# Attention in 64x32 TensorE tiles, with values in two banks, stacked net inputs and six exponential buffers

## The edit

All products of attention and all side work use tiles of 64 rows (contraction) by 32 columns. Each score step is 8 matmuls of 512 columns instead of 2; the two row halves write to different banks. The values' product splits the 128 keys into two halves, with a PSUM bank each in slot 2, and the eviction adds the two banks. Scores have two slots instead of three, and run three steps ahead; the exponentials have six buffers instead of four. The second net's product with the high weights takes the high and low inputs side by side (512 columns). Each side piece comes in two phases, in which the row halves swap banks, and a piece waits until the piece before has ended. VectorE adds the two halves of each side bank as it reads it.

```diff
-HIDDEN_KTS, OUT_KTS, PROJECTION_KT, BEFORE_PROJECTION = [0, 2, 4, 6, 8, 10, 13, 14], [0, 2, 4, 6, 8, 10, 12, 14], 11, 6
-FIRST_HIDDEN_KTS = [4, 6, 7, 9, 10, 12, 13, 14]
+HIDDEN_AT, FIRST_HIDDEN_AT, PROJECTION_AT, BEFORE_PROJECTION = [0, 7, 14, 26], [5, 12, 19, 26], 21, 6
+OUT_AT, OUT_PIECES = 1, 3 * HB // 2
+RING, AHEAD = 6, 3
 NORM_UNITS, Y_UNITS = [3, 5, 7, 9], {11: 0, 13: 1, 15: 2}
-O_ROWS = [list(range(DK + 1)) + [DK] * (ROW - DK - 1), [DK] * DK + list(range(DK))]
+SUM_ROW, FIRST_COLUMN = [DK, DK - 1], [0, -DK]
...
+class Turns:
+
+
+    def __init__(self, eng, sem):
+        self.eng, self.sem, self.n = eng, sem, 0
+
+    def given(self, instruction):
+        self.n += 1
+        return instruction.then_inc(self.sem, 1)
+
+    def taken(self):
+        if self.n:
+            self.eng.wait_ge(self.sem, self.n)
...
+            ring = [p_sb[:, i, :] for i in range(4)] + [area[:, 0:SLOT], area[:, 3 * SLOT:4 * SLOT]]
+            o_banks, side = slot[2], slot[3]
...
-                        if n % 2 == 0:
-
-                            act.wait_ge(pv_done, UNITS2 * TILES * b + n // 2 + 1)
-                        act.activation(p_sb[:, n % 4, :], slot[n % 3][:, :], ACT.Exp, scale=0.25 / GROW ** 2).then_inc(exp_done, 1)
+                        if n % 2 == 0 and UNITS2 * TILES * b + n // 2 > 0:
+
+                            act.wait_ge(pv_done, UNITS2 * TILES * b + n // 2 + 3 - RING // 2)
+                        act.activation(ring[n % RING], slot[n % 2][:, :], ACT.Exp, scale=0.25 / GROW ** 2).then_inc(exp_done, 1)
...
-                    dve.stream_shuffle(o_sb[:, n % 2, :], o_bank, O_ROWS[n % 2]).then_inc(o_read, 1)
+                    dve.tensor_reduce(o_sb[:, n % 2, :], o_banks[:, :].rearrange("p (k n) -> p n k", k=2), AX.X, ALU.add).then_inc(o_read, 1)
...
+                def hidden_read(b, i, d):
+                    n = HB * (HALVES * b + i) + 2 * d
+                    dve.wait_ge(hid2_made, n + 2)
+                    for z in range(2):
+                        both = side[:, z * CHUNK:(z + 1) * CHUNK].rearrange("p (k n) -> p n k", k=2)
+                        dve.tensor_reduce(hid_one[:, z, :], both, AX.X, ALU.add).then_inc(hid2_read, 1)
+                    dve.wait_ge(hid2_read, n + 2)
...
+                def hidden_part(b, i, d, phase, pieces, last):
+
                     tok = slice(HALF_TOK * i, HALF_TOK * (i + 1))
-                    for n, (w, src) in enumerate(((w1_hi, xt_hi), (w1_hi, xt_lo), (w1_lo, xt_hi))):
-                        for f in range(2):
-                            mm = narrow(bank, w[:, f, k * P:(k + 1) * P], src[:, f, tok], n + f == 0, n == 2 and f == 1)
-                    mm.then_inc(hid2_made, 1)
-
-                def second_out_part(b, i, k):
+                    if phase == 0 and pieces[0] == (0, 0):
+                        hidden_free(b, i, d)
+                    else:
+                        turns.taken()
+                    for low, f in pieces:
+                        for r in range(2):
+                            z = r ^ phase
+                            for j in range(P // ROW):
+                                at = (2 * d + z) * P + ROW * j
+                                out_ = side[ROW * j:ROW * (j + 1), z * CHUNK:(z + 1) * CHUNK]
+                                if low:
+                                    mm = pe.matmul(out_[:, 0:HALF_TOK], w1_lo[rows_of(r), f, at:at + ROW], xt_hi[rows_of(r), f, tok],
+                                                   start=False, stop=(phase == 1), skip_group_check=True)
+                                else:
+                                    mm = pe.matmul(out_, w1_hi[rows_of(r), f, at:at + ROW], xt_parts[rows_of(r), :, f, tok],
+                                                   start=(f == 0 and phase == 0), stop=(phase == 1), skip_group_check=True)
+                    if phase == 1 and last:
+                        mm.then_inc(hid2_made, 2)
+                    else:
+                        turns.given(mm)
...
+                        pe.wait_ge(exp_done, UNITS2 * STEPS * b + n - 1 + 3)
+                        pair = GH // 2 * g + n % 2
+                        for r in range(2):
+                            rows_ = slice(HALF * r, HALF * r + ROWS)
+                            for j in range(P // ROW):
+                                at = kt * P + ROW * j
+                                mm = pe.matmul(slot[n % 2][ROW * j:ROW * (j + 1), r * CHUNK:(r + 1) * CHUNK], k_st[rows_, pair, at:at + ROW],
+                                               q_st[rows_, pair, c_ * CHUNK:(c_ + 1) * CHUNK], start=True, stop=True, skip_group_check=True)
+                        mm.then_inc(scores_made, 1)
+
+                    def values(unit, kt):
+
+                        a, g, c_ = PAIRED_UNITS[unit]
+                        u = UNITS2 * b + unit
+                        if kt == 0:
+                            pe.wait_ge(o_read, u + 1)
+                            if unit == 0:
                                 pe.wait_ge(ff_read, CHUNKS * b + 1)
-                            for k in range(2):
-                                pair, rows_ = GH // 2 * g + n % 2, slice(HALF * k, HALF * k + ROWS)
-                                mm = pe.matmul(slot[at % 3][:, k * CHUNK:(k + 1) * CHUNK], k_st[rows_, pair, kt * P:(kt + 1) * P],
-                                               q_st[rows_, pair, c_ * CHUNK:(c_ + 1) * CHUNK], start=True, stop=True)
-                            mm.then_inc(scores_made, 1)
-
-                    scores(0, 0)
-                    for unit, (a, g, c_) in enumerate(PAIRED_UNITS):
-                        u = UNITS2 * b + unit
-                        net_kts = OUT_KTS if unit % 2 else HIDDEN_KTS if unit else FIRST_HIDDEN_KTS
+                        pe.wait_ge(exp_done, STEPS * u + 2 * kt + 2 + 3)
+                        for r in range(2):
+                            for j in range(GH):
+                                n = STEPS * unit + 2 * kt + j // 2
+                                at = (DK + 1) * (GH * g + j) + FIRST_COLUMN[g]
+                                mm = pe.matmul(o_banks[ROW * j:ROW * (j + 1), r * CHUNK:(r + 1) * CHUNK], v_flat[rows_of(r), a, kt, at:at + ROW],
+                                               ring[n % RING][rows_of(r), (j % 2) * CHUNK:(j % 2 + 1) * CHUNK],
+                                               start=(kt == 0), stop=(kt == TILES - 1), skip_group_check=True)
+                        mm.then_inc(pv_done, 1)
+
+                    def side_piece(unit, half):
+
+                        i = unit // 2
+                        if unit % 2:
+                            phase, k = divmod(half - OUT_AT, OUT_PIECES)
+                            if phase in (0, 1):
+                                pieces = [(0, k)] if k < HB else [(1, 2 * (k - HB)), (1, 2 * (k - HB) + 1)]
+                                second_out_part(b, i, phase, pieces, k == OUT_PIECES - 1)
+                            return
+                        for d, at in enumerate(HIDDEN_AT if unit else FIRST_HIDDEN_AT):
+                            if d < HB // 2 - 1 and at <= half < at + 6:
+                                phase, k = divmod(half - at, 3)
+                                hidden_part(b, i, d, phase, ([(0, 0)], [(0, 1)], [(1, 0), (1, 1)])[k], k == 2)
+                            if d == HB // 2 - 1 and at <= half < at + 4:
+                                phase, k = divmod(half - at, 2)
+                                hidden_part(b, i, d, phase, [(0, k), (1, k)], k == 1)
+                        if unit > 0 and PROJECTION_AT <= half < PROJECTION_AT + 4:
+                            phase, t = divmod(half - PROJECTION_AT, 2)
+                            projection_part(b, unit - 1, t, phase)
+
+                    for n in range(AHEAD):
+                        scores(n)
+                    for unit in range(UNITS2):
                         for kt in range(TILES):
-
-                            if kt + 1 < TILES:
-                                scores(unit, kt + 1)
-                            elif unit + 1 < UNITS2:
-                                scores(unit + 1, 0)
-                            if kt in net_kts:
-                                (second_out_part if unit % 2 else second_hidden)(b, unit // 2, net_kts.index(kt))
-                            if kt == PROJECTION_KT and unit > 0 and unit % 2 == 0:
-                                out_projection(b, unit - 1)
+                            n = STEPS * unit + 2 * kt
+                            if n + AHEAD < UNITS2 * STEPS:
+                                scores(n + AHEAD)
+                            side_piece(unit, 2 * kt)
+                            if kt > 0:
+                                values(unit, kt)
+                            if n + AHEAD + 1 < UNITS2 * STEPS:
+                                scores(n + AHEAD + 1)
                             if kt == 0:
-
-                                pe.wait_ge(o_read, u + 1)
```

(137 more changed lines are left out.)

29 lines of the change are left out of this document (12 added, 17 removed).

## What the kernel has to compute

```python
def mha(xin, ...):                       # B=4, S=2048, 8 heads of 16
    q, k, v = (xin @ w.T + b for each)
    a = softmax(q @ k.T / sqrt(16)); return (a @ v) @ wo.T + bo
def attn(xn):
    x1 = layernorm(xn[..., :128] + mha(xn[..., :128], first weights))
    xs = holt(xn)                        # exponential smoothing along the sequence
    x2 = layernorm(xs[..., :128] + mha(xs[..., :128], second weights))
    y = concatenate([x1, x2])
    return layernorm(y + relu(y @ w_ff1.T + b_ff1) @ w_ff2.T + b_ff2)
def ffn(xn):                             # the "second net", 256 -> 1024 -> 256
    return relu(xn @ W1 + b1) @ W2 + b2
xn = layernorm(x)
out = x + attn(xn) + ffn(xn)
```

## Baseline

| | us | |
|---|---|---|
| measured time | 2521.16 | median of three |
| span of the profiled execution | 2517.1 | that execution, first to last instruction |
| TensorE matmul busy | 2449.2 | 97% |
| ScalarE busy | 2181.0 | 87% |
| VectorE busy | 1342.0 | 53% |
| TensorE weight loads busy | 963.6 | 38%, beside the matmuls |

### Its profile

How to read it: one execution, slowest core, us unless ns; L and a number is a source line. 1 busy time by engine, 2 the same in 40 slices (tenths; PEclk the granted TensorE clock), 3 DMA queues, 4 the chain that set the end, 5 groups by cost and what they waited for, 6 DMA issues and landing times.

```text
span 2517.1 us, 66734 instructions
## 1 busy us (share of the span) xinstructions
PE 2449.2 (97%) x29057; PEld 963.6 (38%) x29057; DVE 1342.0 (53%) x3059; ACT 2181.0 (87%) x2419; POOL 382.6 (15%) x375
## 2 busy tenths in 40 slices
PE   6899999999999999999999999999999999999995
PEld 4233333336633333334653333333564333333354
DVE  5344445557734445555774444444676444455576
ACT  5899999986499999997569999999657999999952
POOL 1200110003510020000440002000063000100053
PEclk9999999999999999999999999999999999999998
DMA  8100220006110030000610003000151001200001
GB/s 222 56 19 18 46 41 12 6 6 129 51 44 18 19 61 10 10 6 6 145 60 19 18 18 62 10 10 6 58 93 52 10 10 30 42 10 10 6 30 44
DMA packets 49677, 95.96 MB, mean 38 GB/s; under 512 B 7888, under 2 KB 32464, under 8 KB 48992
## 3 DMA queue, kind: packets, MB, share of 16 engines
q1 hardware_dynamic: 42880, 76.92, 11.2%
q0 software_dynamic: 6496, 14.69, 3.7%
HBM read 57.45 MB, written 34.08 MB: 36 GB/s over the span
## 4 chain that ended last, share of the span: by engine, by line
PE 92%; ACT 3%; DVE 2%; DMA 1%; POOL 1%; issue 1%; SPq 0%; DVEq 0%; ACTq 0%; POOLq 0%
PE slot L1492 37%; PE slot L1466 22%; PE slot L1252 17%; PE slot L1525 5%; PE slot L1541 5%; PE slot L1370 2%; ACT p_sb L744 1%; POOL p_sb L618 1%; PE slot L1379 1%; PE slot L1317 1%; PE slot L1361 1%; PE slot L1355 1%; PE slot L1334 1%; ACT area L759 1%; ACT p_sb L760 1%
## 5 line engine op out<-in xcount | busy, mean ns | idle before, releaser
L744 ACT ACTIVATE p_sb<-slot 128x1024 f32<-128x1024 f32 x2048 | 1902.2, 1029 | 61.6 <-PE slot L1466 61.6
L1492 PE MATMUL slot<-p_sb,v_sb 128*17 128x512 f32 x8192 | 1068.0, 595 | 6.4 <-ACT p_sb L744 6.0
L1466 PE MATMUL slot<-q_st,k_st 50*128 50x512 f16 x4096 | 621.5, 382 | 6.1 <-ACT p_sb L744 3.2
L1466 PEld LDWEIGHTS slot<-q_st,k_st 50*128 50x128 f16 x4096 | 117.1, 94 | 875.0 <-ACT p_sb L744 870.7
L923 DVE SCALAR_TENSOR_TENSOR second<-slot,second 128x256 f32<-128x256 f32 x64 | 27.2, 425 | 594.0 <-PE slot L1252 594.0
L1492 PEld LDWEIGHTS slot<-p_sb,v_sb 128*17 128x17 f32 x8192 | 181.7, 96 | 222.9 <-ACT p_sb L744 205.3
L911 DVE TENSOR_SCALAR hid_one<-slot,b_grown 128x256 f32<-128x256 f32 x256 | 123.9, 484 | 235.4 <-PE slot L1252 234.6
L1252 PE MATMUL slot<-w_parts,hid_parts 128*32 128x256 f16 x6144 | 214.9, 274 | 0.0
L1252 PE MATMUL slot<-xt_parts,w_parts 128*32 128x256 f16 x6144 | 214.8, 274 | 0.0
L1252 PEld LDWEIGHTS slot<-w_parts,hid_parts 128*32 128x32 f16 x6144 | 141.4, 96 | 110.0 <-issue 108.6
L1252 PEld LDWEIGHTS slot<-xt_parts,w_parts 128*32 128x32 f16 x6144 | 141.1, 96 | 110.3 <-issue 108.6
(11 more groups left out here) (117 smaller groups left out, 1734.9 us busy)
## 6 DMA issues: line engine op xcount, KB each, us to landing
part_dram<-p_sb SPq DMA_DIRECT2D x16, 1024.0 KB, 4.1
xn<-x SPq DMA_DIRECT2D x16, 512.0 KB, 4.9
second<-x SPq DMA_DIRECT2D x32, 256.0 KB, 3.1
ffn_dram<-second SPq DMA_DIRECT2D x32, 256.0 KB, 2.0
area<-ffn_dram SPq DMA_DIRECT2D x16, 512.0 KB, 5.3
out<-area SPq DMA_DIRECT2D x15, 512.0 KB, 3.3
k_st<-part_dram SPq DMA_DIRECT2D x24, 256.0 KB, 11.6
k_st<-part_dram POOLq DMA_DIRECT2D x48, 128.0 KB, 3.9
```

Source lines behind the costliest of these rows:

```text
L744: act.activation(p_sb[:, n % 4, :], slot[n % 3][:, :], ACT.Exp, scale=0.25 / GROW ** 2).then_inc(exp_done, 1)
L1466: mm = pe.matmul(slot[at % 3][:, k * CHUNK:(k + 1) * CHUNK], k_st[rows_, pair, kt * P:(kt + 1) * P], q_st[rows_, pair, c_ * CHUNK:(c_ + 1) ...
L1492: mm = pe.matmul(o_bank[ROW * j:ROW * j + DK + 1, :], v_sb[:, a, kt, GH * g + j, :], p_sb[:, n % 4, (j % 2) * CHUNK:(j % 2 + 1) * CHUNK], ...
```

## On the chip

Change in run time: +2.2%.

The kernel takes 2,574.28 us after the change (2,569.71 to 2,583.91), against 2,521.16 before: ratio 1.0217, with a 95% interval of 1.0197 to 1.0237. It is slower by 53 us.

What follows compares the result with a forecast made beforehand. With TensorE dropping under ScalarE, the prediction took ScalarE's 2,048 exponentials at 0.928 us as the floor: 2,521 - 45 (faster pace) + 20 (two-slot chain, pieces, longer reads) = 2,496 us, range 2,466 to 2,560.

Steps and rivals of the forecast that it cites:

- the longer eviction: Attention's values: VectorE's eviction gets longer; counted only within the shared 0.04 us per four exponentials, 20 us in all.
- two other effects: Pieces with 16 short matmuls may exceed 0.22 us, and VectorE's side bank reads are longer; inside the shared 20 us.
- the pace that was forecast: ScalarE in attention: 0.928 us per exponential, plus the loss of 0.04 us per four exponentials.
- Two engines equally loaded before: Attention stage: TensorE's average 1.85 us per key tile against 1.86 for ScalarE's two exponentials.
- Loss at changes of tile shape, 0.1 to 0.25 us per key tile: TensorE in attention: time the change can give back per key tile, dropping TensorE under ScalarE.
- The floor of 0.928 us per exponential: ScalarE: all 2,048 exponentials at 0.928 instead of 0.950 us, saving 45 us, to 2,476 us.
- The chain through two slots, 0.04 us per four exponentials: TensorE needs about 1.67 us plus two signals, ScalarE allows 1.76; with longer pieces, reads and eviction, costs 20 us.
- The way to the other side, slower issue of four times the instructions, with 0.15 us per four exponentials: TensorE issues slower than columns stream, so the chain exceeds its allowance: 2,553 us; slower overall given 0.38.

## Looking back

### Why the prediction was wrong

2,496 us was forecast, in a range of 2,466 to 2,560, and a gain was held likelier. The kernel took 2,574.28 us.

**The main cause is the handover of the value banks at the ends of units**, where VectorE must have read ("evicted") the sums of one unit before TensorE may write those of the next. It is about half of the 53 us. The values now fill two banks, and VectorE adds them in 1.225 us where it took 0.746 us to read one. The first six intervals between exponentials grew by 37.8 us over all 64 units, of 52.2 us that the attention stages grew in the profiled executions. With the reading of the banks, and the wait for it, taken out, the kernel took 2,548.16 us, 26 us less.

The length of the reading is most of this. With the values always ahead of the second score step the kernel took 2,583.22 us; with the reading cut from 1.23 to 0.73 us besides, 2,554.34, as 60 x 0.48 = 29 says; with no reading, 2,548.16. In these three the first six intervals stand 50.4, 23.5 and 14.8 us over 0.90 each, in the kernel before 8.1. The changed kernel puts a score step ahead of the first values. There TensorE hardly waits for the reading, but the values come late and in close succession, and the price is nearly the same: 45.9. That the third score slot, spent on the second value bank, would have bridged this time is argued, and not shown by a run.

The handover is the step that failed: the prediction named the longer eviction, but gave it no term of its own. It shared 20 us with two other effects, spread evenly as 0.04 us per four exponentials. At the pace that was forecast, 0.928 + 0.01 = 0.938 us per exponential, the 2,044 intervals of the attention stages would have taken 1,917 us; the trace has 1,974. Of these 57 us, 31 lie in the first six intervals of the units and 26 in all the others.

**Two engines equally loaded before: right, nearly.** TensorE led the chain with 92%; it needed 1.85 us for a key tile on average, ScalarE 1.81 at its true pace.

**Loss at changes of tile shape, 0.1 to 0.25 us per key tile: right.** A key tile without side work needs 2 x 0.22 + 0.86 = 1.30 us of TensorE, where it took 1.52. Putting only the score steps back to 64x128 gave 2,799.23 us. By "TensorEngine Tiling (Array Packing)" of the Trainium skill, section "Key Properties", a change of tiling mode drains TensorE. The runs agree: 0.10 to 0.11 us at each change.

**The floor of 0.928 us per exponential: too high.** That was busy time divided by count. Undisturbed exponentials start 0.90 us apart in both kernels, so the stages before had 1,922 - 2,044 x 0.90 = 82 us to give, not 45. Taken alone the error made the forecast too careful.

**The chain through two slots, 0.04 us per four exponentials: right in kind, too small.** From the end of an odd exponential to the start of the third one after it the medians in the trace are 0.05 to the score step, 0.45 to the values (step, piece, and at times a short wait), 0.86 to the next score step and 0.47 to the exponential: 1.83 us. ScalarE at 0.90 allows 3 x 0.90 - 1.02 = 1.68. The excess is 0.15 us, and four exponentials take 0.92 + 0.91 + 0.92 + 1.01 = 3.76 instead of 3.60, medians again. The forecast had 4 x 0.928 + 0.04 = 3.75. That this agrees is luck: a floor too high by 0.11 and a chain too short by 0.12 cancel. On average the excess is larger, as the mean time around the chain is 1.89 us outside the unit starts. The kernel before lost about as much there, waiting on a slower TensorE through three slots: 74.3 us over 0.90 beyond the sixth interval of the units, against 88.7 after. So TensorE's gain bought nothing here. With the side pieces cut to 64 columns, as many instructions as before, the kernel took 2,528.01 us, 46 us less; with this and the reading of the value banks out, 2,509.1, where the two alone give 46 + 26 = 72 us and both together 65.

**The way to the other side, slower issue of four times the instructions, with 0.15 us per four exponentials: wrong as a mechanism.** The eight matmuls of a step start about 3 ns apart and run side by side. The chain does exceed its allowance by 0.15 us, but by the lengths of its steps. Instructions cost something else: in the eighth unit of every batch, while the second branch's data are loaded, TensorE stops for 1.2 to 1.5 us in the midst of a step or a piece with nothing in the profile to wait for, and that unit's later intervals grew by 8.4 us in all. Instruction DMA packets, of 16 KB each, rose from 230 to 430. "Runtime: NRT & Kernel Launch" of the Trainium skill, section "Instruction fetch mechanics", says that the sequencer fetches its instructions in blocks through a DMA queue of its own. The trace fits that: the last such packet before each of the four holes took 1.62 to 1.72 us, where the median is 1.04. But the run without reading of the value banks has as many instructions and about as many packets, some of them as slow, and no such hole in its eighth units. So the number of instructions alone does not make the holes, and no run here separated the fetch from other causes.

The profiled executions differ by 65 us: 37.8 in the first six intervals of the units, 8.4 in the later ones of the eighth unit, 6.0 in the others, and 13 outside of the attention stages, whose part changes from run to run. A kernel with the new tiles and three score slots was not tried: the second value bank takes the third slot's place.

### What to carry to other kernels

When two engines share the load, a faster one gives nothing by itself: write down the ring of waits between them (here exponential, score step, piece, values, score step) and compare its length with what the slower engine allows, before and after. A buffer moved from a ring to an accumulator can cost twice, by the shorter ring in every step, and at each handover, where the reading of the accumulator either stands on the path or pushes the work around it out of step. Give the handover a term of its own, the number of handovers times what the reading gets longer (here 60 x 0.48 us). Take the pace of a pipelined engine from start to start of undisturbed instructions, not from busy time over count.

### What the runs showed of the hardware

Eight 64x32 tiles truly run at once: eight fp16 matmuls of 512 columns take 0.22 us from start to start, at a granted clock of 1.00 (the 2.4 GHz level), and 16 of 64 columns occupy TensorE for 0.06 us before the next product starts. Nearly twice the number of matmuls (29,057 to 54,529) shows no cost of issue in these starts; the holes in the eighth unit are the one place where the instructions may have cost time. Changing the tile shape costs 0.10 to 0.11 us each time: between 64x128 and 64x32 a score step took 0.32 us instead of 0.22, and the values ahead of one 0.97 instead of 0.86. In the kernel before, with 128-row tiles for the values, the same product took 0.96, and a pair of score steps 0.54 instead of 0.44.
